# Half of an image's mix moved from the next convolution stage to the projection stage after it

**Trace summary.** One profiled execution on the slowest core, in us unless ns is written; L12 is line 12 of the kernel. 1 busy time (PEld: TensorE's weight loads), 2 busy tenths in 40 slices (PEclk: granted clock), 3 DMA queues, 4 the chain that ended last, 5 costly groups with the idle time before them and its releaser, 6 DMA issues.

```text
span 5121.6 us, 106020 instructions
## 1 busy us (share of the span) xinstructions
PE 4395.5 (86%) x31816; PEld 3056.4 (60%) x31816; DVE 2914.6 (57%) x5667; ACT 2155.8 (42%) x4073; POOL 1299.1 (25%) x1160
## 2 busy tenths in 40 slices
PE   8789988899888998789977999889997799987963
PEld 4666566565665656656566555665566665665641
DVE  5762478525775257742677336782367723786233
ACT  5344443444434454343633445334453354533410
POOL 1235012350123402234022430225202151122510
PEclk9899999999989999899999999999998999998975
DMA  5579559994699847998479974899658996499938
GB/s 162 152 235 328 183 152 299 319 311 167 171 298 320 295 164 197 293 324 283 151 206 300 325 254 147 245 303 330 225 160 256 299 337 213 134 291 305 332 123 275
DMA packets 860391, 1263.11 MB, mean 247 GB/s; under 512 B 101742, under 2 KB 496287, under 8 KB 860096
## 3 DMA queue, kind: packets, MB, share of 16 engines
q1 hardware_dynamic: 823232, 1167.98, 68.9%
q0 software_dynamic: 36864, 91.31, 8.9%
HBM read 689.64 MB, written 478.15 MB: 228 GB/s over the span
## 4 chain that ended last, share of the span: by engine, by line
PE 51%; DVE 16%; SPq 9%; issue 8%; DMA 7%; ACT 2%; DVEq 1%; ACTq 0%
PE ps L1280 20%; PE ps L1290 8%; DMA conv_out<-work 6%; PE ps L1139 5%; DVE work L853 4%; PE ps L1123 3%; SPq L315 3%; DVE yst L878 3%; DVE work L858 2%; SPq L321 2%; PE ps L1108 2%; PE ps L1227 2%; PE ps L1146 2%; PE ps L1128 1%; PE ps L1312 1%
## 5 line engine op out<-in xcount | busy, mean ns | idle before, releaser
L1227 PE MATMUL ps<-work,arena 128*128 128x384 f16 x3072 | 1094.3, 356 | 343.3 <-ACT work L583 252.1
L583 ACT COPY work<-ps 128x384 f32<-128x384 f32 x1024 | 486.9, 488 | 1160.2 <-DMA conv_out<-work 976.1
L910 DVE SCALAR_TENSOR_TENSOR yst<-ps,xr 128x512 f32<-128x512 f32 x512 | 329.7, 686 | 1055.2 <-PE ps L1280 1006.1
L1227 PE MATMUL ps<-work,side 128*128 128x224 f16 x3072 | 838.0, 273 | 0.1
L1280 PE MATMUL ps<-work,pwh 128*128 128x512 f16 x3072 | 755.2, 383 | 67.7 <-issue 67.7
L1227 PE MATMUL ps<-work,ends 128*128 128x192 f16 x3072 | 792.3, 258 | 0.0
L1227 PEld LDWEIGHTS ps<-work,arena 128*128 (+1 forms) x3072 | 448.2, 146 | 486.6 <-issue 400.3
L853 DVE TENSOR_TENSOR work<-work,k_mask 128x2304 f16<-128x2304 f16 x512 | 691.4, 1350 | 3.9
L473 POOL DMA_DIRECT2D side<-arena x64 | 43.8, 684 | 2310.9 <-DVE arena L710 1357.2
L506 POOL TENSOR_TENSOR work<-work 128x1536 f16<-128x1536 f32 x128 | 396.9, 3101 | 658.6 <-ACT work L604 658.6
L1280 PEld LDWEIGHTS ps<-work,pwh 128*128 128x128 f16 x3072 | 303.5, 104 | 379.9 <-issue 79.7
(11 more groups left out here) (185 smaller groups left out, 6591.1 us busy)
## 6 DMA issues: line engine op xcount, KB each, us to landing
xr<-in_x SPq DMA_DIRECT2D x512, 512.0 KB, 7.3
conv_out<-work SPq DMA_DIRECT2D x1024, 192.0 KB, 4.4
block_out<-yst SPq DMA_DIRECT2D x256, 512.0 KB, 5.6
xr<-block_out SPq DMA_DIRECT2D x256, 512.0 KB, 5.7
out<-yst SPq DMA_DIRECT2D x256, 512.0 KB, 4.5
arena<-conv_out SPq DMA_DIRECT2D x128, 768.0 KB, 7.9
work<-conv_out SPq DMA_DIRECT2D x120, 768.0 KB, 7.9
side<-arena POOLq DMA_DIRECT2D x128, 360.0 KB, 8.5
```

Of the source, the lines that this page charges most:

```text
L583: S.copy(gst[s].rearrange("p (g e s) -> p g e s", e=2, g=GROUPS), conv_groups(ps[s][:, 0:OUT3]))\
L910: ins = V.scalar_tensor_tensor(out=yst[g][:, h, :], in0=ps[2 * g + h][:, :], scalar=1.0 / (PW1_SCALE * PW_SCALE), in1=xr[s][:, h, :], op0= ...
L1227: return T.matmul(out, lhs, rhs, start=start, stop=stop, skip_group_check=True)
```

**Old kernel.**

| what | value |
|---|---|
| median of 3 runs | 5118.72 us (5115.02 to 5121.7) |
| the profiled execution, its own time | 5123.4 us |
| span of the profile | 5121.6 us |
| mean granted TensorE clock | 0.929 |
| busy: PE / DVE / ACT / POOL | 4395.5 / 2914.6 / 2155.8 / 1299.1 us |
| SyncE's queues (q1): bytes, share of 16 engines | 1167.98 MB, 68.9% |
| HBM read and written | 689.64 and 478.15 MB |
| y to `block_out`, y back, result to `out` | 256 transfers each, 512 KB, 5.6 / 5.7 / 4.5 us to landing |

**Reference program.**

```python
def layer0(x):                                    # x (8, 256, 128, 128)
    h = einsum('bchw,oc->bohw', x, pw1_w) + pw1_b
    scores = sigmoid(relu(h.mean((2, 3)) @ fc1_w.T + fc1_b) @ fc2_w.T + fc2_b)
    mask = ones at the top 128 scores of each image
    h = relu(h)
    offsets = tanh(h.mean((2, 3)) @ off_w.T + off_b).reshape(B, 3, 2)
    sel = (h * mask)[:, :128]
    for i, (size, base) in enumerate([(3, dw3), (5, dw5), (7, dw7)]):
        w = base[:128] * (1 + sigmoid(offsets[:, i, 0])) + tanh(offsets[:, i, 1])
        outs.append(depthwise(sel, w, size))
    return einsum(concat(outs), pw_w[:, :384]) + pw_b + x

def layer1(x):                                    # this x is the y below
    x_proj = einsum('bchw,mc->bmhw', x, w_in)     # 16 maps
    f = fftshift(fft2(x_proj))
    hist = 180 angle bins of mean |f| over the maps, high radii only
    gain = map from the two highest peaks of the smoothed hist
    x_enh = ifft2(ifftshift(f * gain)).real
    return x + einsum('bmhw,cm->bchw', x_enh, w_out)    # the mix
```

**Change tried.**

`y` is stored into the output array itself, and each mix reads a chunk there and writes it back; `block_out` is gone. In a convolution stage only the first 16 chunks of the last image's mix are done, one after every eighth channel. The other 16 are done one convolution stage and one output stage later, in the projection stage of image n for image n - 2: after every second chunk, into the y buffer `yst` in place and with PSUM banks 6 and 7. The first projection stages (n = 0 and 1) have none; at the end of the kernel 16 chunks of image 6 are mixed between the pieces of the last histogram, and then the 32 of image 7. The maps are loaded for one chunk at a time into a buffer of their own, `enh_in`, and the second part of the tap table (`tap_sum[1]`), which was loaded into `yst` at the start of the projection stage, is now loaded into `xr` at its end. The first four x loads of a projection stage stand ahead of a wait for the last projections. The histogram's sum and the peaks' spread use PSUM bank 4 in place of 6.

```diff
@@ -58,7 +58,9 @@
 HALF_TABLES = ("mask1", "mask2", "lower", "high16", "pick", "binrow")
 
 
-XQ = 3 * NCH
+XQ = 2 * NCH
+LATE = NCH // 2
+YA, YC, YD = 16 * LATE // 2, 16 * (NCH - LATE) // 2, 16 * NCH // 2
 FD, FA = 42, 3
 OFFSETS, ADDED, LOW0, LOW1 = 26, 32, 39, 41
 LP, LA, LD = 30, 22, 73
...
@@ -150,7 +152,8 @@
         work4 = sb("work4", [P, 2 * MP], F16)
         xproj = work4[:, :].bitcast(F32).rearrange("p (m y) -> p m y", m=M)
         enh_hl = work4[:, :].rearrange("p (t m x) -> p t m x", t=2, m=M)
-        enh_in = [work4[0:3 * M, 2 * i * CHUNK:2 * (i + 1) * CHUNK] for i in range(2)]
+        enh2 = sb("enh_in", [3 * M, 2 * CHUNK], F16)
+        enh_in = [enh2[:, i * CHUNK:(i + 1) * CHUNK] for i in range(2)]
 
         xh, xl = ([work4[:, (2 * h + i) * KH * CHUNK:(2 * h + i + 1) * KH * CHUNK].rearrange("p (h x) -> p h x", h=KH)
                    for i in range(2)] for h in range(2))
...
@@ -159,7 +162,7 @@
         yst2 = sb("yst", [P, 2 * KH * CHUNK])
         yst = [yst2[:, s * KH * CHUNK:(s + 1) * KH * CHUNK].rearrange("p (h x) -> p h x", h=KH) for s in range(2)]
         spare = xr2[1].rearrange("p h x -> p (h x)")
-        tap_sum = [spare[:, 0:TAPS0], yst2[:, 0:TAPS - TAPS0]]
+        tap_sum = [spare[:, 0:TAPS0], xr2[0].rearrange("p h x -> p (h x)")[:, 0:TAPS - TAPS0]]
         pwT = spare[:, TAPS0:TAPS0 + 3 * C].rearrange("p (q c) -> p q c", q=3)
         xs = sb("xs", [P, KH, NCH])
         relu_hi = sb("relu_hi", [P, NCH])
...
@@ -274,33 +277,73 @@
 
             def load_x(n, phase, j, s):
                 sp.wait_ge(x_used, n * XQ + j * 4 + (phase * NCH + (1 + s if phase else 2 * (s // 2) + 2)))
+                sp.sem_inc(passed["sp"], 1)
                 src = x_in_d[bass.ds(n, 1), :, :, bass.ds((j * 4 + s) * CHUNK, CHUNK)].rearrange("n h p x -> p (n h) x")
                 sp.dma_start(xr[s], src).then_inc(x_in[s], 16)
 
-            def phase_a(n, onehots):
+            def image(n, c):
+                return out_d[bass.ds(n, 1), :, :, bass.ds(c * CHUNK, CHUNK)].rearrange("n h p x -> p (n h) x")
+
+            def load_enhanced(m, c, q, free=True):
+
+                if free:
+                    sp.wait_ge(mix_ready, m - 1)
+                    sp.sem_inc(passed["sp"], 1)
+                px = bass.ds(c * CHUNK, CHUNK)
+                sp.dma_start(enh_in[q][0:2 * M, :], e_flat[:, px]).then_inc(e_in[q], 16)
+                sp.dma_start(enh_in[q][2 * M:3 * M, :], e_flat[0:M, px]).then_inc(e_in[q], 16)
+
+            def store_mixed(n, m, c, q):
+                sp.wait_ge(mixed, m + (1 + C2))
+                sp.sem_inc(passed["sp"], 1)
+                sp.dma_start(image(n, c), yst[q]).then_inc(y_out[q], 16)
+
+            def late_load(n, k):
+
+                sp.wait_ge(y_out[k % 2], (n - 1) * YI + (16 + YD + 16 * (k // 2)))
+                sp.sem_inc(passed["sp"], 1)
+                sp.dma_start(yst[k % 2], image(n - 2, LATE + k)).then_inc(y_in[k % 2], 16)
+                load_enhanced((n - 1) * NCH + (k - LATE), LATE + k, k % 2)
+
+            def late_store(n, k):
+                store_mixed(n - 2, (n - 1) * NCH + (k - LATE), LATE + k, k % 2)
+
+            def phase_a(n, onehots, late):
                 sp.wait_ge(pw_ready, n * NCH + C2)
                 sp.sem_inc(passed["sp"], 1)
                 sp.dma_start(fc1T, t["fc1T"]).then_inc(fcw_in, 16)
                 sp.dma_start(fc2T, t["fc2T"]).then_inc(fcw_in, 16)
                 if onehots:
+                    for s in range(4):
+                        load_x(n, 0, 0, s)
                     sp.wait_ge(xp_ready, n * NCH + C2)
                     sp.sem_inc(passed["sp"], 1)
-                    for i in range(2):
-                        sp.wait_ge(y_out[i], (n - 1) * YI + (YI // 2 + 16))
-                        sp.sem_inc(passed["sp"], 1)
-                sp.dma_start(tap_sum[1], t["taps"][:, TAPS0:TAPS]).then_inc(taps_in, 16)
-                with sp.Fori(0, J4 // 4) as jj:
-                    for i in range(8):
-                        load_x(n, 0, jj * 2 + i // 4, i % 4)
-                        if onehots and i % 2 == 0:
-                            load_onehot(n, jj, i // 2)
-                with sp.Fori(J4 // 4, J4 // 2) as jj:
-                    for i in range(8):
-                        load_x(n, 0, jj * 2 + i // 4, i % 4)
+                    if late:
+                        for i in range(2):
+                            late_load(n, i)
+                    else:
+                        for q in range(2):
+                            sp.sem_inc(y_out[q], YA)
+                    for c in range(4, NCH + 4):
+                        if c < NCH:
+                            load_x(n, 0, c // 4, c % 4)
+                        if c % 2 == 0 and c // 2 - 2 < NOH:
+                            load_onehot(n, (c // 2 - 2) // 4, (c // 2 - 2) % 4)
+                        k = (c - 5) // 2
+                        if late and c % 2:
+                            late_store(n, k)
+                        elif late and c >= 6 and k + 2 < LATE:
+                            late_load(n, k + 2)
+                else:
+                    with sp.Fori(0, J4) as j:
+                        for s in range(4):
+                            load_x(n, 0, j, s)
                 sp.wait_ge(hb_ready, n * NCH + (NCH + CX))
+                sp.sem_inc(passed["sp"], 1)
                 sp.wait_ge(x_used, n * XQ + (CX + NCH))
                 sp.sem_inc(passed["sp"], 1)
                 sp.dma_start(tap_sum[0], t["taps"][:, 0:TAPS0]).then_inc(taps_in, 16)
+                sp.dma_start(tap_sum[1], t["taps"][:, TAPS0:TAPS]).then_inc(taps_in, 16)
                 sp.dma_start(pwT, t["pwT"]).then_inc(taps_in, 16)
 
             def load_onehot(n, jj, i):
...
@@ -309,31 +352,7 @@
                 sp.sem_inc(passed["sp"], 1)
                 sp.dma_start(onehot[i % 2], t["onehot"][:, bass.ds((jj * 4 + i) * OHU, OHU), :]).then_inc(oh_in[i % 2], 16)
 
-            def load_enhanced(j, i):
-
-                px = bass.ds((j * 4 + 2 * i) * CHUNK, 2 * CHUNK)
-                sp.dma_start(enh_in[i][0:2 * M, :], e_flat[:, px]).then_inc(e_in[i], 16)
-                sp.dma_start(enh_in[i][2 * M:3 * M, :], e_flat[0:M, px]).then_inc(e_in[i], 16)
-
-            def load_y(n, j, s):
-                sp.wait_ge(x_used, n * XQ + j * 4 + (NCH + 1 + s))
-                sp.sem_inc(passed["sp"], 1)
-                sp.dma_start(xr[s], y_dram[:, :, bass.ds((j * 4 + s) * CHUNK, CHUNK)].rearrange("h p x -> p h x"))\
-                    .then_inc(x_in[s], 16)
-
-            def store_out(n, j, s):
-
-                sp.wait_ge(x_used, n * XQ + j * 4 + (NCH + CX + 1 + s))
-                sp.sem_inc(passed["sp"], 1)
-                sp.dma_start(out_d[bass.ds(n - 1, 1), :, :, bass.ds((j * 4 + s) * CHUNK, CHUNK)]
-                             .rearrange("n h p x -> p (n h) x"), yst[s % 2]).then_inc(y_out[s % 2], 16)
-
-            def start_mix(n, gated):
-                for i in range(2):
-                    sp.wait_ge(y_out[i], (n - 1) * YI + (YI // 2 + 16))
-                    sp.sem_inc(passed["sp"], 1)
-                for s in range(2):
-                    load_y(n, 0, s)
+            def store_enhanced(n):
                 sp.wait_ge(l_dve, (n - 1) * LD + LD)
                 sp.wait_ge(l_act, (n - 1) * LA + LA)
                 sp.sem_inc(passed["sp"], 1)
...
@@ -341,22 +360,22 @@
                     .then_inc(e_out, 16)
                 sp.wait_ge(e_out, (n - 1) * 16 + 16)
                 sp.sem_inc(passed["sp"], 1)
-                for i in range(2):
-                    load_enhanced(0, i)
-                if gated:
-                    sp.wait_ge(fc_dve, n * FD + FD)
-                    sp.sem_inc(passed["sp"], 1)
-                for s in range(2, 4):
-                    load_y(n, 0, s)
-
-            def mix_group(n, j, s, more):
-                store_out(n, j, s)
-                if more:
-                    load_y(n, j + 1, s)
-                    if s % 2:
-                        sp.wait_ge(mix_ready, (n - 1) * NCH + j * 4 + (s + 1))
-                        sp.sem_inc(passed["sp"], 1)
-                        load_enhanced(j + 1, s // 2)
+
+            def first_y(n, q, free):
+                sp.dma_start(xr[q], image(n - 1, q)).then_inc(y_in[q], 16)
+                load_enhanced((n - 1) * NCH + q, q, q, free)
+
+            def load_y(n, j, q):
+                sp.wait_ge(mixed, (n - 1) * NCH + j * 2 + (q - 1 + C2))
+                sp.sem_inc(passed["sp"], 1)
+                sp.dma_start(xr[q], image(n - 1, j * 2 + q)).then_inc(y_in[q], 16)
+                load_enhanced((n - 1) * NCH + j * 2 + q, j * 2 + q, q)
+
+            def mix_group(n, j, g, more):
+                if g % 2:
+                    store_mixed(n - 1, (n - 1) * NCH + j * 2 + g // 2, j * 2 + g // 2, g // 2)
+                    if more:
+                        load_y(n, j + 1, g // 2)
 
             def conv_group(n, j, g):
                 for s in range(4):
...
```

(220 more changed lines are left out.)

**Forecast.** Mixed convolution stages were taken as bound by DMA transfers. Halving their mix gave -245 us; +84 in projection stages, +21 for the taps and +42 at the end made -98, thus 5020 us, range 4940 to 5110.

**After the run.** Run time went up by 2.5%.

The kernel takes 5250.06 us as the median of 4 runs (5243.61 to 5253.96) against 5120.21 us before: the ratio is 1.0252 (95% interval 1.0237 to 1.0267), about 130 us more. The forecast was 98 us less.

What follows compares the result with a forecast made beforehand.

Steps and rivals of the forecast that it cites:

- The mixed stage is bound by transfers: Convolution stage with a full mix: 125 us of DMA work plus 99 us for the mix's 34 MB make 224 us.
- The 0.72: DMA share read in the convolution stage without a mix; times its 174 us it gave 125 us of DMA work.
- The gain of 245 us in seven stages: Convolution stages with half the mix: about 189 us each, 35 us less, in seven passes -245 us.
- The projection stages, +14 us each, +84: Six projection stages taking the moved mix: 7 us more per half, 14 us per image, +84 us.
- The tap table loaded later: Taps' second part loaded only after the projection, beside the halo copies: 3 us each, +21 us.
- The last histogram, +42 us for its transfers: Kernel's end: 17 MB move into the last histogram's 26 us stretch, now needing about 67 us of transfers: +42 us.
- The rival: SyncE's single queue stalls every projection chunk 2 us: projection +64 us, 300 us in all, about 5320 us; slower 0.10.

**Why the prediction was wrong.**

**The main cause.** Halving the mix in the convolution stage shortened that stage by 7 us (225.2 to 218.2 us) instead of 35, because what can still be gained there is held by a collision of transfers and not by their amount. In six of the stage's eight blocks of 16 channels GpSimd issues halo copies (on-chip copies from `arena` to `side` and `ends`, which the convolution's matmuls read), and they take 46.7% of the 16 DMA engines over 16 us; the mix issued at their start takes 12 us for its store and 13 us for its load (3 and 4 us elsewhere), the convolution's stores wait behind them, and ScalarE, out of buffers, waits about 11 us each time (10.5 to 11.4 us in image 3; 5.9 us at most in the stage without a mix). The change removed every second mix and kept the one in that place. Outside the halo copies TensorE is busy 12.6 of 13 us, so fewer transfers there gain little: ScalarE's waits for stores fell by 35 us in the stage of image 3, and 27 of them came back as waits for TensorE. With the transfers of only the mix beside the halo copies left out, the stage took 192.7 us and the kernel 5071.14 us; with those of the other mix left out, the same bytes, 218.5 us and 5246.48 us. With the halo copies left out the stage took 173.4 us and the kernel 4919.93 us. The rest of the loss was moved work: the projection stages became 16 us longer each, +98 us in six, and the end of the kernel 75 us longer.

**"The mixed stage is bound by transfers" (125 + 99 = 224 us, as measured): the step that failed.** The amounts were right: VectorE is busy 164 us in the new stage where 166 were forecast, and a DMA share of 0.78 over 220 us is 172 us where 175 were. That the stage's length follows from them was wrong; the match of the sum before the change was luck. The 0.72 was read from a window of 20 us; over the whole unmixed stage the share is 0.68, which makes the sum 217 us beside a measured 225. The sum took the DMA share of the unmixed stage as work that could be packed densely, and a share of 1.0 beside a matching sum as proof of a limit. With each y transfer of the kernel before cut to half its bytes its stage went from 225.2 to 212.0 us only, and in the changed kernel the stage stayed (218.2 and 218.5 us) when a quarter of the full mix's transfers was left out away from the halo copies. A busy share counts a slow transfer as much as a fast one: beside the halo copies the engines were 0.8 to 1.1 busy at 179 to 210 GB/s (four windows of 2 us from 2088 to 2096 us), in the final mix before the change 0.98 at 339.

**The gain of 245 us in seven stages** was therefore 49 us; this alone moves the forecast of 5020 us to 5216 us.

**The projection stages, +14 us each, +84, as both halves fill up: about right in size.** They grew by 16.3 us each, +98 in six. In image 3 the second half has VectorE busy 62.1 us of 77, where it was 53.9 of 69 before. But transfers came in as well: among the largest shares of the chain of waits (the work that ended last, followed back step by step to what released it) none was a transfer before the change, and after it the loads of one-hot tables are 10.3% of the first half, and one-hot tables, x loads and stores of the mix together 20.3% of the second. No run separated these parts.

**The tap table loaded later, 3 us each, +21: half of it,** 1.4 us from a projection to its first eviction in each of seven images, +10 us; no run shows that the table is the cause.

**The last histogram, +42 us for its transfers: right in size, partly by luck, and the final mix was left out.** The histogram's matmuls span 65 us instead of 25. The transfers' amount is not what shows as the limit there: the DMA share was 0.87 in those 65 us, and 47.6% of the chain of waits was `enh_in<-enhanced`, loads of the enhanced maps. Not forecast: the 32 mixes at the end take 128 us from the first to the last addition, where they took 98, and the DMA rate there fell from 339 to 252 GB/s. The maps are loaded for one chunk at a time, each load waiting for the product two chunks earlier; 38.5% of the chain of waits from 5110 us to the end is again `enh_in<-enhanced` (31.6% went through the map loads before). With those loads left out the additions took 95 us.

**The rival, a projection stage stalled by x loads behind the mix's waits in SyncE's queue, 5320 us:** it named the right side of the result and the wrong stage. The projection grew by 16 us and not by the 64 of a stall; in image 3 no engine waits more than 3 us for x loads and one-hot tables in either half.

Two things stay open. The first is the last 19 us. A stage without any mix takes 174 us, and one with the transfers of a single mix per block, away from the halo copies, 192.7 us, with all additions and products; half a mix also costs 19 us where the halo copies are left out (154.8 to 173.4 us). No run separates the additions and products from the transfers. The second is the cure. The collision is shown by leaving transfers out; no run kept them all and shortened the stage, by moving them or by giving ScalarE more buffers. The one that moved both mixes of a block earlier ended with the loads just ahead of the halo copies again, a stage of 222.0 us and 5280.14 us in all.

The Trainium skill, page "DMA: Bandwidth & Descriptors", section "Queues, rings and completion order", says that each DMA engine serves the queues it has work for in turn, a packet at a time. The trace fits this in outline only: in the 16 us beside the halo copies their queue held 46.7% of the engines' time and SyncE's 39.4%. The order of single packets was not looked at.

**What to carry to other kernels.**

Before counting on bytes removed from a stage, find the one wait per period that is long, here 11 us in each 29 us, and see which of the transfers that one would remove are in flight during it. For those in flight elsewhere, see which engine is next in line: here TensorE was busy 12.6 of 13 us, and most of what was saved came back as waits for it. When a transfer burst from another queue comes at a fixed point of a loop, try to keep large loads and stores out of the microseconds just ahead of it and in it (with them left out there the stage fell by 25 us; moving them with all work kept was not achieved here). Leaving out every second mix and keeping the one beside the burst gave 7 of 225 us. When a prefetch is cut from two chunks to one in the same buffer space, look for the place where it stands alone on the path, here the final mix.

**What the runs showed of the hardware that was not expected.**

- A stage with the DMA engines less busy can be longer: 218.5 us at a share of 0.67 and 192.7 us at 0.76.
- The on-chip halo copies moved 1.42 MB in 46.7% of 16 us, which is 7.5 us of all 16 engines and 190 GB/s, while the final mix before the change moved 339 GB/s. How much of that time is due to SyncE's transfers beside them was not separated.
- The time that an issue takes on SyncE is no steady cost: a map load of 32 KB took 0.36 us in one place and 2 to 5 us beside the halo copies. The chain of waits passes through these slow issues, yet they are a symptom: where the same loads issued in 0.4 us just before the halo copies, the stage was no shorter (222.0 us), and without the map loads neither (217.3 us), since the first store behind them was issued 5 us sooner after the copies' start and took 9.3 us in place of 5.3 to land.
- The long wait costs again afterwards: TensorE, without a matmul from 2098 to 2102 us, then had a granted clock of 0.50, the lower level, in the windows 2102 to 2106 us, and the stage's mean was 0.90, where it was 0.99 without the halo copies.
